# Moving the q/k/v sums and the scaling ahead of the decoding of two weight steps, in an eight-core attention and MLP kernel

**Profile.** The page is one execution under the profiler, slowest core; times in us unless marked ns, Lnnn a source line. Parts: engine busy times, 40 slices in busy tenths (PEclk is TensorE's granted clock), DMA queues, the critical chain, the costliest instruction groups (busy, mean ns, idle before and its releaser), DMA issues.

```text
span 270.9 us, 4039 instructions; the slowest of 8 cores (268.8 to 270.9 us)
## 1 busy us (share of the span) xinstructions
PE 252.1 (93%) x1437; PEld 212.7 (79%) x1437; DVE 180.8 (67%) x404; ACT 122.1 (45%) x214; POOL 97.6 (36%) x134
## 2 busy tenths in 40 slices
PE   7799897999999999999979999999999797999990
PEld 5688457888888888888868888898788366988990
DVE  2799976988989864427884533379744876563654
ACT  1498832465455434232512427453345521563412
POOL 2158456776776850006670005304200344100002
PEclk9799999999999999999999999999999999999997
DMA  5944300233230023000000084000000000000002
GB/s 126 253 148 120 116 0 2 60 107 97 87 92 27 2 64 129 2 0 0 2 0 0 1 269 175 1 2 0 0 0 2 0 0 1 2 0 2 0 0 79
DMA packets 8467, 13.36 MB, mean 49 GB/s; under 512 B 1376, under 2 KB 7536, under 8 KB 8192
## 3 DMA queue, kind: packets, MB, share of 16 engines
q1 hardware_dynamic: 8448, 13.11, 16.4%
HBM read 12.58 MB, written 0.52 MB: 48 GB/s over the span
## 4 chain that ended last, share of the span: by engine, by line
PE 76%; DVE 10%; issue 4%; ACT 4%; POOL 2%; DMA 2%; SPq 0%; DVEq 0%; POOLq 0%; ACTq 0%
PE ps L336 23%; PE ps L338 22%; PE ps L337 22%; PE ps L352 3%; PE ps L346 2%; DMA x<-x_in 2%; DVE xn L901 2%; DVE xl L909 1%; PE ps L597 1%; ACT qT L739 1%; PE ps L491 1%; DVE ps L986 1%; POOL frstd L1324 1%; ACT xh L671 1%; DVE hsum L1168 1%
## 5 line engine op out<-in xcount | busy, mean ns | idle before, releaser
L336 PE MATMUL ps<-xl,wfh 128*128 128x512 f32 (+1 forms) x136 | 52.6, 387 | 2.9 <-DVE hid L1059 1.5
L338 PE MATMUL ps<-xh,wfl 128*128 128x512 f32 (+1 forms) x136 | 52.0, 382 | 0.0
L337 PE MATMUL ps<-xh,wfh 128*128 128x512 f32 (+1 forms) x136 | 51.7, 380 | 0.0
L758 ACT ACTIVATE hh<-hid 128x512 fp32r<-128x512 f32 x32 | 20.2, 632 | 49.3 <-DVE hid L1059 49.3
L1065 DVE TENSOR_TENSOR hl<-hid,hh 128x512 fp32r<-128x512 f32 x32 | 29.6, 926 | 15.5 <-ACT hh L758 15.5
L336 PE MATMUL ps<-wfl,hh 128*128 128x256 f32 x128 | 36.2, 283 | 0.0
L337 PE MATMUL ps<-wfh,hh 128*128 128x256 f32 x128 | 36.2, 283 | 0.0
L338 PE MATMUL ps<-wfh,hl 128*128 128x256 f32 x128 | 36.2, 283 | 0.0
L1379 POOL TENSOR_TENSOR weight<-code,sc 128x384 f32<-128x384 fp8e4 x32 | 32.2, 1027 | 8.9 <-DVE code L961 8.9
L1059 DVE TENSOR_TENSOR hid<-hid,ps 128x512 f32<-128x512 f32 x32 | 21.7, 677 | 20.0 <-PE ps L338 12.7
L336 PEld LDWEIGHTS ps<-xl,wfh 128*128 128x128 f32 x136 | 25.6, 189 | 7.5 <-DVE hid L1059 1.7
(11 more groups left out here) (188 smaller groups left out, 551.6 us busy)
## 6 DMA issues: line engine op xcount, KB each, us to landing
pk<-packed SPq DMA_DIRECT2D x16, 192.0 KB, 2.4
sc<-scales SPq DMA_DIRECT2D x16, 192.0 KB
w1raw<-w SPq DMA_DIRECT2D x1, 1408.0 KB, 8.1
w2raw<-w SPq DMA_DIRECT2D x1, 1408.0 KB, 12.3
x<-x_in SPq DMA_DIRECT2D x4, 256.0 KB, 6.5
wcraw<-wl SPq DMA_DIRECT2D x1, 1024.0 KB, 6.5
waraw<-wqkv SPq DMA_DIRECT2D x3, 256.0 KB, 6.6
out<-x SPq DMA_DIRECT2D x2, 256.0 KB, 2.9
```

What stands on the lines that cost most here:

```text
L336: pe.matmul(dst, ah, bl, start=start and k == 0, stop=False, skip_group_check=not group_check)
L337: pe.matmul(dst, ah, bh, start=False, stop=False, skip_group_check=not group_check)
L338: last = pe.matmul(dst, al, bh, start=False, stop=stop and k == n - 1, skip_group_check=not group_check)
L758: act.activation(hh[n % SLOTS][:], hid[par][:], ACT.Copy).then_inc(S["hid_hi"], 1)
```

**Old kernel.**

| | before |
|---|---|
| time, median of 3 runs | 273.15 us (273.05 to 273.42) |
| the profiled execution: its time | 272.7 us |
| its span, slowest core | 270.9 us (the eight: 268.8 to 270.9) |
| PE busy | 252.1 us, 93% of the span |
| DVE busy | 180.8 us, 67% |
| ACT busy | 122.1 us, 45% |
| POOL busy | 97.6 us, 36% |
| granted TensorE clock, mean of each core | 0.985 to 0.994 |

**Computes.**

```python
def attn(x, W, b):                       # x: 4 x 1024 x 256
    q, k, v = split(x @ W + b, 3)
    qn = q / norm(q, axis=1)             # over the 1024 tokens
    kn = k / norm(k, axis=1)
    return qn * sum(kn * v, axis=1)      # one factor for each of 256 columns
def ffn(x, gate, up, down, scales):      # MLP of 2048, weights decoded from 4-bit codes
    return (gelu(x @ Wg.T) * (x @ Wu.T)) @ Wd.T
x = x + layernorm(attn(layernorm(x), ...))
x = x + layernorm(ffn(layernorm(x), ...))
...                                      # a gated linear attention, then 8 experts, top 2
```

**Change tried.** On ACT the unpacking of step 4 and the high part of step 2 go behind the copies and squares of the second half of k and q. On DVE the codes of step 4 go from ahead of the column totals to behind the scaling of the first piece, and the low part of step 2 goes to between two later LayerNorm operations. POOL's low part of step 3 now waits for DVE's low part of step 2, where it waited for the normalised piece FB + 1. TensorE starts the turning of the first piece after each half of its columns is scaled, in that order, and does one clock-keeping matmul call in place of three ahead of it.

```diff
             def attention_turn(U):
-                if U == 0:
-                    pe.wait_ge(S["scaled"], 1)
-                else:
+                if U > 0:
                     pe.wait_ge(S["scaled_act"], U)
-                for t in range(PT):
-                    for k in range(KC):
+                for k in range(KC):
+                    if U == 0:
+                        pe.wait_ge(S["scaled"], k + 1)
+                    for t in range(PT):
                         at = U * PW + t * P
                         last = pe.transpose(update_source(UA + U)[:, t, k * P:(k + 1) * P], qT[:, k, at:at + P], ident[:])
                 last.then_inc(S["u_turned"], 1)
...
             pe.wait_ge(S["k_done"], NG * KC)
-            keep_clock(3)
+            keep_clock(1)
...
             keys(1, 0)
             queries(1, 0)
+            keys(1, 1)
+            queries(1, 1)
             pack(EARLY)
             dequant_hi(2)
-            keys(1, 1)
-            queries(1, 1)
...
             def scale(p):
                 for m in range(KC):
                     cols = slice(p * PW, (p + 1) * PW)
-                    last = dve.tensor_scalar(qT[:, m, cols], qT[:, m, cols], colc[:, m:m + 1], None, ALU.mult)
-                last.then_inc(S["scaled"], 1)
+                    dve.tensor_scalar(qT[:, m, cols], qT[:, m, cols], colc[:, m:m + 1], None, ALU.mult) \
+                        .then_inc(S["scaled"], 1)
...
             codes(3)
-            codes(EARLY)
-            dequant_lo(2)
...
             scale(0)
+            codes(EARLY)
             update_stats(UA, "u_turned", 1)
...
             front_lo(FB)
             front_norm(FB + 1)
+            dequant_lo(2)
             front_lo(FB + 1)
...
             front(FB)
             front(FB + 1)
-            pool.wait_ge(S["f_xn"], FB + 2)
+            pool.wait_ge(S["dq_lo_v"], 2)
             dequant_lo(EARLY - 1)
             dequant(EARLY)
```

**Predicted.** DVE was taken to set the pace from the last projection to the first MLP matmul, TensorE from there on. A gain of 1.65 - 0.15 = 1.5 us gave 271.65, predicted as 271.7 us, range 270.9 to 272.6.

**Outcome.** The edit hardly moved the run time (-0.38%).

The changed kernel takes 272.29 us (median of 12 runs; the kernel before, 12 runs beside it, 273.29). The ratio of the two is 0.9962, with a 95% interval of 0.9953 to 0.9970: about 1.0 us, 0.4%, faster. One of the 12 runs after fell into a slow state of the chip, at 292.29 us: the median counts it, the ratio does not.

A forecast was written before the change was run, and what follows sets the result against it.

The forecast's parts named there:

- second v sum: Between last projection and MLP: should start as soon as the last projection ends, about 30.3 instead of 31.95, 1.65 us less.
- the codes of step 4 between scaling and statistics: On DVE, where it idles 0.81 us: estimated at 0.8 to 1.1 us in all, losing about 0.15 us.
- The turn by halves: TensorE's first turn, started after each scaled half: claimed to be hidden behind the codes of step 4; no size given.
- The low part of step 2: On DVE ahead of the second xl: 0.95 us at its old place, claimed to fit 1.45 us of idle time.
- The fear that fewer clock-keeping matmuls would let the clock fall: After QKV: ten clock-keeping matmuls take twice as long, first MLP piece 3.0 us later, 276.1; any slower result had chance 0.08.
- POOL gains less than TensorE: POOL gains about half a microsecond less than TensorE, but what it feeds has about that much slack left.
- nearly all of the gain should reach the end: From the MLP's start at 42.80 TensorE bounds the kernel, so nearly all of the 1.5 us should reach the end.

**Why the prediction was right, and where its sum was off.**

The main cause of the measured 1.0 us is that the second v sum no longer waits for ACT's late square and for DVE's decoding ahead of the column totals. On the mean of eight cores it starts 0.44 us after the start of the last projection matmul in place of 1.97, that is, as soon as the matmul has ended. The first MLP matmul follows 11.21 us after that projection matmul in place of 12.83: 1.6 us earlier. About half a microsecond of it is given back at step 3 of the MLP (steps from 0), because POOL's work falls behind. From there to the end nothing changes (217.5 us both times).

- The second v sum was predicted to start 1.65 us earlier; it did so by 1.53 us on the mean and by 1.67 between the two slowest cores. Both engines' lists had to change for it. With ACT's order put back (and the two dropped clock-keeping calls with it) the MLP started at 12.76 us again and the kernel took 0.12% longer than before; with ACT's new order alone it started at 12.75.
- The prediction took off 0.15 us for the codes of step 4 between scaling and statistics. Against the kernel before they cost nothing: their three operations took 0.20, 0.26 and 0.36 us beside an idle POOL, and the statistics began right behind them, 0.72 us after the scaling, where DVE had idled 0.81 us before. The statistics started 1.62 us earlier, on the mean.
- The turn by halves was said to be hidden behind the codes. Nearly so: with the turn waiting for both halves the MLP started 0.09 us later.
- The low part of step 2 was said to fit into DVE's 1.45 us of idle time ahead of the second xl. It did, with 0.58 us of idle time left.
- The fear that fewer clock-keeping matmuls would let the clock fall did not come true: the granted clock was 1.00, the 2.4 GHz level, from 29 to 42 us in both kernels, though PE stood idle for 0.92 us ahead of the first turn. The prediction missed that cutting those calls is part of the gain: with three of them put back, the first turn had to wait for them, and the MLP started 0.43 us later (ratio 0.9985 in place of 0.9962).
- The step that failed is the sentence that POOL gains less than TensorE "but what it feeds has about that much slack left", and with it "nearly all of the gain should reach the end". POOL's low part of step 3 now waits for DVE's low part of step 2 and starts 1.58 us after the first MLP matmul, in place of 0.72; POOL's list behind it is 0.87 us later against the MLP. The next result, the reciprocal deviation for an update piece, had 0.44 us of slack before DVE used it. What reaches TensorE is a later one, POOL's low part of step 4, and that had none: DVE's shift of the codes of step 5 runs beside it and ends 0.06 to 0.07 us after it on every core, DVE's product of step 1 follows 0.6 us behind the shift, and PE starts step 3 on that product (on the slowest core before, the product ended at 53.21 us, and PE started at 53.26 without any idle time). On the mean, POOL's low part of step 4 now ends 9.60 us after the first MLP matmul in place of 9.07 and the product starts at 10.28 in place of 9.75; PE waits 0.39 us there, and step 3 comes 0.5 us late against the MLP's start. The prediction named no instruction for its slack, and no semaphore ties the shift to this one of POOL's.

That the low part of step 4 is the link, and not the reciprocal, is shown by the changed kernel with POOL's reciprocals moved ahead of its decoding of step 4. DVE's shift then started at nearly the same time (8.25 us after the first MLP matmul; 8.30 in the changed kernel), but POOL's low part came behind it, and it was over at 8.44 in place of 9.67. That kernel lost most of the gain even so: ACT waited 1.86 us for the decoding, the product waited for ACT, step 3 came 0.18 us earlier, PE waited 0.70 us one step later, and the ratio to the kernel before was 0.9992.

With POOL's old wait put back in the changed kernel, its low part of step 3 started 0.87 us earlier but took 2.50 us beside DVE's in place of 1.85 alone, which ate most of the head start: the low part of step 4 ended 0.22 us earlier, and step 3 came 0.22 us earlier with it (ratio 0.9955, with an interval that overlaps the changed kernel's). The other 0.3 us was not brought back in any run, but the rows show where it sits. In this kernel as in the changed one POOL's two small products ahead of the low part of step 4 took 0.74 us in place of 0.34: a DVE subtraction (line 1065) had started 0.15 us before them, where before the change they came first. And before the change POOL had idled 0.68 us ahead of that low part. So 0.87 + 0.39 - 0.68 gives 0.58 us of delay for the changed kernel, 0.54 measured, and 0.65 + 0.39 - 0.68 gives 0.36 with the old wait, 0.32 measured. That POOL without this stretch would give the rest back is worked out from these rows, not tried.

The sum that holds is 1.6 us gained up to the MLP, less 0.5 us lost at step 3: 1.1 us, against 1.0 measured. The forecast of 271.7 left out the second term; the measured 272.29 lies in its range of 270.9 to 272.6 because the range was wide enough for it.

**What to carry to other kernels.**

When the critical stage is shortened, work out for every engine off it how far it now lies behind the new schedule, and follow each of its results through the consumer's queue to the next instruction on which the bottleneck engine waits; the slack that counts is the smallest along that queue, not that of the wait that the result serves by name. Look also for instructions that run beside each other on DVE and POOL without a semaphore between them: here such a pair carried the delay. Where two engines' lists both hold up a result, neither reordering pays alone, so a trial of one half says nothing about the whole. Where the start of a stage jitters between executions, count from a common instruction on each core: in the changed kernel the eight cores then agreed within 0.02 us on the start of the MLP, while their spans differed by 1.5 us.

**What the runs showed of the hardware that was not expected.**

DVE's shift of 128x96 codes took 0.20 us with POOL idle and 1.36 us beside POOL's low part; in the changed kernel it ended at 52.17, 0.06 us after POOL's instruction (50.27 to 52.11). In the other direction, with POOL's old wait put back, DVE's low part started 0.17 us ahead of POOL's; DVE's took 0.96 us as always and POOL's 2.50 in place of 1.85. And POOL's two small products took 0.74 us in place of 0.34 when DVE's subtraction (line 1065) had started 0.15 us before them. In these three cases the one that started later paid most of the overlap: 1.16 of 1.30 us for the shift, 0.65 of 0.79 for POOL's low part, 0.39 of 0.53 for the small products.

The Trainium skill, page "SBUF — State Buffer", section "Who interferes with whom", says that DVE and GpSimd contend for a shared port pair, that it is "an exclusive lock", and that a DVE instruction with two SBUF inputs contends with a GpSimd instruction that reads SBUF. The traces agree where DVE has two SBUF inputs: its low part cost POOL's 0.65 us, its subtraction cost the small products 0.39. The shift has one SBUF input, so the last of these sentences does not cover it; that it waited out POOL's instruction to within 0.06 us is what the trace shows.
